# Routing's norms, logits and sigmoid moved into the penalty stage; the threshold search started ahead of the ranking

**Profile.** One profiled execution on the slowest core, in us unless ns is written; L12 is line 12 of the kernel. 1 busy time (PEld: TensorE's weight loads), 2 busy tenths in 40 slices (PEclk: granted clock), 3 DMA queues, 4 the chain that ended last, 5 costly groups with the idle time before them and its releaser, 6 DMA issues. The chain is left out here.

```text
span 833.0 us, 15810 instructions; the slowest of 8 cores (826.5 to 833.0 us)
## 1 busy us (share of the span) xinstructions
PE 642.8 (77%) x5976; PEld 414.2 (50%) x5976; DVE 514.8 (62%) x1685; ACT 423.5 (51%) x972; POOL 91.0 (11%) x123
## 2 busy tenths in 40 slices
PE   4768678753689999999999986686555588676885
PEld 2432222221447676666767662556444267544773
DVE  3769999968976666666766643665412545334642
ACT  1579999973335555555555530424232355334542
POOL 0000000014510000000000000101000422013310
PEclk9979988776789999999999999578555678767875
DMA  3200000000000000000000000200000100030000
GB/s 86 51 24 26 13 26 14 13 10 10 1 1 10 11 1 11 1 11 11 1 2 1 2 1 0 85 1 2 4 4 3 30 1 1 1 112 1 1 1 7
DMA packets 11627, 12.30 MB, mean 15 GB/s; under 512 B 4376, under 2 KB 8992, under 8 KB 11552
## 3 DMA queue, kind: packets, MB, share of 16 engines
q1 hardware_dynamic: 11552, 11.29, 4.6%
HBM read 11.16 MB, written 0.13 MB: 14 GB/s over the span
## 5 line engine op out<-in xcount | busy, mean ns | idle before, releaser
L901 ACT ACTIVATE prob<-prob,nmax 128x512 f32<-128x512 f32 (+7 forms) x128 | 97.7, 765 | 65.0 <-DVE nmax L830 65.0
L830 DVE CUSTOM_DVE_ANT_0 prob<-ps,pen 128x512 f32<-128x512 f32 (+7 forms) x128 | 90.6, 755 | 44.9 <-PE ps L751 44.9
L293 ACT ACTIVATE yT<-pen,cand 128x1024 bf16<-128x1024 f32 (+1 forms) x124 | 114.1, 923 | 0.8
L773 PE MATMUL ps<-ident,prob 128*128 128x128 f32 x576 | 81.1, 282 | 8.7 <-DVE pT L841 4.4
L841 DVE COPY pT<-ps 128x512 f32<-128x512 f32 (+1 forms) x104 | 66.1, 639 | 19.2 <-PE ps L773 17.5
L773 PEld LDWEIGHTS ps<-ident,prob 128*128 128x128 f32 x576 | 62.2, 142 | 26.4 <-issue 9.9
L319 DVE TENSOR_SCALAR_CACHE_REDUCE yT<-pen,cand 128x640 bf16<-128x640 f32 (+2 forms) x93 | 62.5, 697 | 0.4
L751 PE MATMUL ps<-kT,qT 64*128 64x512 f32 (+3 forms) x192 | 45.1, 596 | 20.3 <-DVE nmax L830 13.5
L567 PE MATMUL ps<-hid,pack 128*128 128x512 f32 x36 | 27.0, 842 | 32.6 <-DVE hid L478 32.6
L911 ACT ACTIVATE pT<-ps 128x512 f32<-128x512 f32 (+1 forms) x72 | 39.0, 552 | 14.0 <-PE ps L773 13.9
L1901 DVE CUSTOM_DVE_ANT_0 yT<-ps,band 128x192 f32<-128x192 f32 x48 | 17.1, 357 | 44.6 <-PE ps L1711 44.4
(11 more groups left out here) (365 smaller groups left out, 1308.0 us busy)
## 6 DMA issues: line engine op xcount, KB each, us to landing
pack<-in_packs SPq DMA_DIRECT2D x9, 256.0 KB, 2.6
wqkv<-in_wqkv SPq DMA_DIRECT2D x2, 768.0 KB, 6.1
srelu<-in_rope SPq DMA_DIRECT2D x2, 512.0 KB, 4.4
wst<-in_qkv_packs SPq DMA_DIRECT2D x4, 192.0 KB, 2.3
wqkv<-in_qkv_packs SPq DMA_DIRECT2D x4, 192.0 KB, 2.3
w<-in_w SPq DMA_DIRECT2D x2, 341.0 KB, 2.8
xp<-in_x SPq DMA_DIRECT2D x1, 512.0 KB, 4.1
wprojT<-in_wprojT SPq DMA_DIRECT2D x1, 512.0 KB
```

The source lines that it names most:

```text
L293: nc.scalar.activation(m.junk[:, joff(t):joff(t) + P * (t + 1)], m.pen[:, t, 0:P * (t + 1)], ACT.Sign, bias=m.candf[:, i:i + 1], scale=-1. ...
L773: ins = nc.tensor.transpose(o, src, m.ident[:])
L830: nc.vector.tensor_tensor_reduce(m.prob[:, n % 2 * 2 + h, at:at + w], m.psf[:, o:o + w], m.pen[:, t, 0:w], 1.0, 3.0e38, ALU.add, ALU.min, ...
L901: nc.scalar.activation(x, x, ACT.Exp, bias=m.nmax[:, q:q + 1], scale=-1.0, accum_out=m.esum[:, q:q + 1]).then_inc(probs_ready, 1)
```

**Old kernel.**

- time, median of 3 runs: 835.72 us (832.54 to 836.24)
- time of the profiled execution: 834.76 us
- its span, slowest core (core 2): 833.0 us
- spans of the eight cores: 826.5 to 833.0 us
- mean granted TensorE clock of the cores: 0.813 to 0.826 of full speed
- busy share, TensorE matmul / VectorE / ScalarE / GpSimd: 77% / 62% / 51% / 11%

**Reference program.**

```python
def _L0_attn_ref(x, W_attn, b_attn, W_proj, b_proj):          # x: layer norm of the input
    ...
    S = jnp.maximum(att[:, 0], 0.0)                           # head 0 alone
    keepS = (i[None, :] != 0) & (i[:, None] != i[None, :])
    S = jnp.where(keepS[None], S, 0.0)
    S_shifted = jnp.roll(S, 1, axis=-2).at[:, 0, :].set(0.0)
    FF = jnp.cumsum(S_shifted, axis=-2)                       # the penalty
    att = att - FF[:, None]
    ...
    sorted_idx = jnp.argsort(FF_mod, axis=-1)                 # keep the keys of lowest penalty
    eff_k = jnp.minimum(memory_budget - 1, i + 1)
    ...

def _L0_ffn_ref(x, gate_w, w_gate, w_up, w_down, sw_gate, sw_up, sw_down):
    ...
    logits = _l2norm(xf) @ _l2norm(gate_w).T                  # routing over 16 experts
    scores = jax.nn.sigmoid(logits)
    topk_scores, topk_idx = jax.lax.top_k(scores, K)          # K = 8
    topk_w = topk_scores / jnp.sum(topk_scores, axis=-1, keepdims=True)
    combine = jnp.sum(jax.nn.one_hot(topk_idx, E, dtype=xf.dtype) * topk_w[..., None], axis=1)
    ...
```

**Modification.** The tokens' squared norms and their root go to ScalarE's part of the penalty stage, ahead of the first relu. The logits go to TensorE behind the turn of tile 2, into bank 1 of PSUM. VectorE clamps and inverts the norms behind the scan of tile 2 and multiplies the logits behind that of tile 5. The sigmoid is the last instruction of ScalarE in the stage. In the experts stage VectorE sets the first candidates ahead of the ranking, ScalarE copies the transposed combination behind the counts of bit 0, and TensorE's two zeroing matmuls stand ahead of the wait for the weights.

```diff
 def penalty_stage(nc, m, loads):
+    LOGITS = m.ps[:, 1, 0:NT * E0]
...
             @block.tensor
                     turn(b)
+                    if b == 2:
+                        pe.wait_ge(gate_ready, 1)
+                        for t in range(NT):
+                            ins = nc.tensor.matmul(LOGITS[:, t * E0:(t + 1) * E0], m.xnT[:, t * P:(t + 1) * P],
+                                                   m.gateT[:, 0:E0], start=True, stop=True)
+                        ins.then_inc(logits_done, 1)
...
             @block.scalar
                 nc.scalar.activation(m.gate_sq, m.gateT[:], ACT.Square).then_inc(gate_sq, 1)
+                for t in range(NT):
+                    nc.scalar.activation(m.silu[:, t // 4, (t % 4) * P:(t % 4 + 1) * P], m.xn[:, t, :], ACT.Square,
+                                         accum_out=m.rs8[:, t:t + 1]).then_inc(token_sq, 1)
                 act.wait_ge(gate_ss, 1)
                 nc.scalar.activation(m.gate_sq, GATE, ACT.Sqrt).then_inc(gate_root, 1)
+                act.wait_ge(token_sq, NT)
+                nc.scalar.activation(m.rs8[:], m.rs8[:], ACT.Sqrt).then_inc(token_root, 1)
...
                     copy(b)
+                act.wait_ge(logits_ready, 1)
+                nc.scalar.activation(m.score[:, :, 0:E0], m.score[:, :, 0:E0], ACT.Sigmoid).then_inc(scores_ready, 1)
...
             @block.vector
                 for b in range(1, NT):
                     scan(b)
+                    if b == 2:
+                        dve.wait_ge(token_root, 1)
+                        token.link(nc.vector.tensor_scalar(m.rs8[:], m.rs8[:], 1e-12, None, ALU.max))
+                        token.link(nc.vector.reciprocal(m.rs8[:], m.rs8[:]))
                     hide_later(b - 1)
+                    if b == 5:
+                        dve.wait_ge(logits_done, 1)
+                        nc.vector.tensor_tensor(m.score[:, :, 0:E0], LOGITS.rearrange("p (t e) -> p t e", e=E0),
+                                                bcast(m.rs8[:].unsqueeze(2), P, NT, E0), ALU.mult).then_inc(logits_ready, 1)
                 hide_later(NT - 1)
...
 def experts_stage(nc, m, packs):
...
             @block.vector
                 ch = Chain(dve, dv)
-                dve.wait_ge(root_ready, 1)
-                ch.link(nc.vector.tensor_scalar(m.rs8[:], m.rs8[:], 1e-12, None, ALU.max))
-                ch.link(nc.vector.reciprocal(m.rs8[:], m.rs8[:]))
-                dve.wait_ge(logits_ready, NT)
-
-                nc.vector.tensor_tensor(m.score[:, :, 0:E0], m.ps[:, 0, 0:NT * E0].rearrange("p (t e) -> p t e", e=E0),
-                                        bcast(m.rs8[:].unsqueeze(2), P, NT, E0), ALU.mult).then_inc(topk_step, 1)
-                dve.wait_ge(scores_ready, 1)
+                sel.dve_start(dve)
                 for t in range(NT):
                     ch.add(nc.vector.max(m.top8[:, t, :], m.score[:, t, 0:E0]))
...
                                         ALU.mult).then_inc(topk_step, 1)
                 base = ch.n
-                sel.dve_start(dve)
...
             @block.scalar
-                for t in range(NT):
-                    nc.scalar.activation(m.silu[:, t // 4, (t % 4) * P:(t % 4 + 1) * P], m.xn[:, t, :], ACT.Square,
-                                         accum_out=m.rs8[:, t:t + 1]).then_inc(sq_ready, 1)
-                act.wait_ge(sq_ready, NT)
-                nc.scalar.activation(m.rs8[:], m.rs8[:], ACT.Sqrt).then_inc(root_ready, 1)
-                act.wait_ge(topk_step, 1)
-                nc.scalar.activation(m.score[:, :, 0:E0], m.score[:, :, 0:E0], ACT.Sigmoid).then_inc(scores_ready, 1)
...
                     sel.act_bit(act, bit)
+                    if bit == 0:
+                        take_combination()      # the two copies that stood ahead of bit 0
...
             @block.tensor
-                for t in range(NT):
-                    nc.tensor.matmul(m.ps[:, 0, t * E0:(t + 1) * E0], m.xnT[:, t * P:(t + 1) * P],
-                                     m.gateT[:, 0:E0], start=True, stop=True).then_inc(logits_ready, 1)
-                pe.wait_ge(topk_step, 2)
+                for half in range(2):
+                    nc.tensor.matmul(m.ps[:, 6 + half, :], m.zeros[:, 0:P], m.xnT[:, half * HALF:(half + 1) * HALF],
+                                     start=True, stop=False, skip_group_check=True)
+
+                pe.wait_ge(topk_step, 1)
...
-                for half in range(2):
-                    nc.tensor.matmul(m.ps[:, 6 + half, :], m.zeros[:, 0:P], m.xnT[:, half * HALF:(half + 1) * HALF],
-                                     start=True, stop=False, skip_group_check=True)
-
```

More of the change, by code:

```diff
@@ L139, in penalty_stage @@
     GATE = m.ps[:, 7, 0:E0]
+    LOGITS = m.ps[:, 1, 0:NT * E0]
     with signals(nc, "qk_done qk_ready att_done relu_ready cut_ready scanned first_zero turned pen_copied pen_ready ch "
-                     "gate_sq gate_ss gate_root") as (
+                     "gate_sq gate_ss gate_root gate_ready token_sq token_root token_step logits_done logits_ready scores_ready") as (
             qk_done, qk_ready, att_done, relu_ready, cut_ready, scanned, first_zero, turned, pen_copied, pen_ready, chs,
-            gate_sq, gate_ss, gate_root):
+            gate_sq, gate_ss, gate_root, gate_ready, token_sq, token_root, token_step, logits_done, logits_ready, scores_ready):
         sums = [m.prob[:, s, :] for s in range(2)]
@@ L253, in _ @@
                 ch.link(nc.vector.reciprocal(m.gate_sq, m.gate_sq))
-                ch.add(nc.vector.tensor_tensor(m.gateT[:], m.gateT[:], m.gate_sq, ALU.mult))
+                nc.vector.tensor_tensor(m.gateT[:], m.gateT[:], m.gate_sq, ALU.mult).then_inc(gate_ready, 1)
+                token = Chain(dve, token_step)
                 for b in range(1, NT):
                     scan(b)
+                    if b == 2:
+                        dve.wait_ge(token_root, 1)
+                        token.link(nc.vector.tensor_scalar(m.rs8[:], m.rs8[:], 1e-12, None, ALU.max))
+                        token.link(nc.vector.reciprocal(m.rs8[:], m.rs8[:]))
                     hide_later(b - 1)
+                    if b == 5:
+                        dve.wait_ge(logits_done, 1)
+                        nc.vector.tensor_tensor(m.score[:, :, 0:E0], LOGITS.rearrange("p (t e) -> p t e", e=E0),
+                                                bcast(m.rs8[:].unsqueeze(2), P, NT, E0), ALU.mult).then_inc(logits_ready, 1)
                 hide_later(NT - 1)
@@ L441, in experts_stage @@
 def experts_stage(nc, m, packs):
-    with signals(nc, "pack0 pack1 sq_ready root_ready dv logits_ready scores_ready topk_step combT_turned "
+    with signals(nc, "pack0 pack1 dv topk_step combT_turned "
                      "combT_ready gates_ready silu_ready hidden_ready used_pack out_done out_ready "
                      "select_step cand_act1 cand_act2 cand_dve1 cand_dve2 act_counted1 act_counted2") as (
-            pack0, pack1, sq_ready, root_ready, dv, logits_ready, scores_ready, topk_step, combT_turned,
+            pack0, pack1, dv, topk_step, combT_turned,
             combT_ready, gates_ready, silu_ready, hidden_ready, used_pack, out_done, out_ready,
@@ L514, in _, with take_combination @@
             def _(act):
-                for t in range(NT):
-                    nc.scalar.activation(m.silu[:, t // 4, (t % 4) * P:(t % 4 + 1) * P], m.xn[:, t, :], ACT.Square,
-                                         accum_out=m.rs8[:, t:t + 1]).then_inc(sq_ready, 1)
-                act.wait_ge(sq_ready, NT)
-                nc.scalar.activation(m.rs8[:], m.rs8[:], ACT.Sqrt).then_inc(root_ready, 1)
-                act.wait_ge(topk_step, 1)
-                nc.scalar.activation(m.score[:, :, 0:E0], m.score[:, :, 0:E0], ACT.Sigmoid).then_inc(scores_ready, 1)
-                for half in range(2):
-                    act.wait_ge(combT_turned, 4 * (half + 1))
-                    nc.scalar.activation(m.combT[0:E0 + 1, half * HALF:(half + 1) * HALF],
-                                         m.ps[0:E0 + 1, half, :], ACT.Copy).then_inc(combT_ready, 1)
+                def take_combination():
+                    for half in range(2):
+                        act.wait_ge(combT_turned, 4 * (half + 1))
+                        nc.scalar.activation(m.combT[0:E0 + 1, half * HALF:(half + 1) * HALF],
+                                             m.ps[0:E0 + 1, half, :], ACT.Copy).then_inc(combT_ready, 1)
                 def silu(n, half):
```

**Estimate beforehand.** The threshold search was taken to bound the kernel, behind a head that only waits. The second bit starting 4.7 us earlier, with the search's rate unchanged, gave 835.7 - 4.7 = 831.0 us, likely 827.5 to 835.5 us.

**Effect.** The kernel now needs 0.56% less time.

| | before | after |
|---|---|---|
| time, median | 835.48 us (11 runs) | 830.35 us (11 runs, 828.2 to 832.11) |
| ratio, 95% interval | | 0.9944 (0.9931 to 0.9957) |
| profiled execution / its span | 834.76 / 833.0 us | 829.35 / 827.6 us |
| spans of the eight cores | 826.5 to 833.0 us | 812.8 to 827.6 us |

The ratio is 4.7 us off 835.48 us, with an interval of 3.6 to 5.8 us; the two medians alone differ by 5.1 us.

A forecast was written before the change was run, and what follows sets the result against it.

The forecast's parts named there:

- The search bounds the stretch, and a head start stays: Threshold search: ScalarE busy 19.78 of 20 us, VectorE 19.15; its rate stays and what follows the stage moves up whole.
- The first bit is counted beside the ranking: Experts stage: ScalarE counts bit 0 while VectorE ranks; ranking takes 3.2 us, then the turns 1.9 us.
- The logits cost 1.8 us at the full clock: Penalty stage, TensorE: sixteen logit passes between two tiles' turns, 3.57 us at the low clock, estimated 1.8 us at full.
- Of these some 1.3 us reach the chain of scans: Penalty stage: of the logits' 1.8 us some 1.3 us reaches the scans; the stage ends about 2.6 us later.
- Table load and sigmoid stand bare behind the last copy: Penalty stage's end, ScalarE, before the barrier: about 1.6 us, of which the last VectorE instruction hides 0.3 us.
- The ranking starts 1.2 us sooner, the second bit 4.7 us sooner: Experts stage: ranking starts near 43.4 us instead of 44.62 us, the second bit near 49.2 us instead of 53.97 us.
- What the forecast gave as the change's first effect: Head ahead of the search: norms, logits and logits' product leave it; norms and logits took 3.57 us on TensorE.
- The way to slower: Penalty chain: low-clock logits hold later tiles by 3.6 us, expert matmuls shift, about 840 us; slower by over 0.5%: 0.09.

**Why the prediction was right, and which step missed.**

The main cause of the measured 4.7 us (ratio 0.9944, 0.9931 to 0.9957) is that ScalarE counts the search's first bit, 3.67 us of work, while VectorE ranks the experts' scores, instead of after the ranking, the turns (TensorE's transposes) and the copies of the weights. With the early start alone the kernel before came to 0.9951 (0.9935 to 0.9967), its second bit 3.81 us earlier. With the move of norms, logits and sigmoid alone it stood at 1.0004 (0.9979 to 1.0028), 0.36 us earlier. Times inside the kernel are medians of eight cores, counted from the first matmul of head 0's tile scores.

- *The search bounds the stretch, and a head start stays.* Right. From the second bit to the attention stage it is 128.31 us before and 128.29 us after. The 4.21 us at the second bit are 4.23 us at the attention stage.
- *The first bit is counted beside the ranking; ranking and turns keep their 3.2 and 1.9 us.* Right for the ranking: to the weights it is 3.20 us in both. The turns took 1.89 us on all eight cores before, and 1.05 to 1.89 us after, as TensorE's granted clock was back at full earlier. That gave 0.20 us that the forecast did not have.
- *The logits cost 1.8 us at the full clock.* Right: 1.86 us. The forecast put their 3.57 us in the kernel before down to the low clock after a pause. The clock was low there, but on the slowest core it had fallen at 38.97 us, 0.04 us after the last turn's end (38.93 us), when the pause had hardly begun.
- *Of these some 1.3 us reach the chain of scans (VectorE's running sums), and the stage ends 2.6 us later.* This is the step that missed. The penalty stage's own work grew by 2.23 us, not 1.3 us, in three terms. The passes in one piece held tile 3's turns back by 0.95 us, less than forecast. VectorE's clamp and inverse of the norms, which the sum had at nothing, held tile 3's scan back by 0.48 us. And 0.80 us came behind those turns, where the granted clock fell from full to half sooner: the four turns of tile 4 took 1.11 us instead of 0.66 us. With the passes in four parts between the turns of four tiles, the stage grew by only 0.50 us and the clock stayed at full for 20.5 us or more, as before. Of the 0.80 us, the part of VectorE's product of the logits (0.28 us) was not separated.
- *Table load and sigmoid stand bare behind the last copy, 1.6 us less 0.3 us.* Right: 1.30 us lay between the end of VectorE's last instruction and the sigmoid's end on the slowest core. The load took 1.28 us, and with it moved to an idle place early in the stage the ranking came 1.16 us and the second bit 1.36 us sooner. On this the Trainium skill, "ScalarE: Activation LUTs", section "What ACT_TABLE_LOAD costs", gives about 1.28 us for the load and 1.38 us more for a drain. The load agrees; the drain does not show here, as the sigmoid starts 1.30 us after the load starts (41.87 to 43.17 us). The same page of the Trainium skill, section "Table sets: the hidden batching unit", says that cheap functions such as relu and copy are in every set. The trace agrees: with the sigmoid's table loaded early, eight relus and eight copies ran on it without another load.
- *The ranking starts 1.2 us sooner, the second bit 4.7 us sooner.* The ranking started 0.34 us sooner, 0.9 us less than forecast, and this is the missed step above. The second bit started 4.21 us sooner, half a microsecond less than forecast: the forecast had 5.8 us from the ranking to the second bit, where it took 5.48 us, and this took back a part of the miss. That the forecast of 831.0 us lies so near to 830.35 us is in part luck. The inside of the kernel explains 4.2 us; from the start of the attention stage to the end, a core takes 644.4 to 650.8 us before and 636.2 to 648.1 us after, a spread wider than the head start, and no cause in the change was found for it.
- *What the forecast gave as the change's first effect* was taking routing out of the head. It is true that 5.05 us ahead of the ranking became 2.48 us, but 2.23 us of it came back in the penalty stage, so this half bought almost nothing. The sum held because it followed one event, the second bit's start, where the 3.67 us of the first bit outweigh what the penalty stage lost.
- *The way to slower* (logits at the low clock hold all tiles by 3.6 us) did not come: the logits ran at the full clock. But the clock did fall sooner behind them, 14.0 to 15.4 us after the first matmul of the tile scores, against 17.5 to 19.0 us before.

Not tried: logits in parts and the table early together; the norms' clamp and inverse at another place; and the three moves of the early start one by one (candidates, copies of the weights, zeroing matmuls).

**What to carry to other kernels.**

When a serial piece stands between two stages, ask first which engine idles beside it and has work that needs none of its results: starting that work earlier was worth 3.8 us here, while moving the piece itself into the stage ahead was worth 0.4 us. Work moved into a stage that is itself a chain between engines is free only in the waits that it fits: sixteen short passes in one piece held the chain by 0.95 us, and up to 0.80 us more was lost behind them at a lower clock; in four parts of 0.52 us they fitted almost wholly. The small instructions that move along count too: VectorE's clamp and inverse, 0.35 us together, started the next scan 0.48 us later. A table load that hid under other engines' work before can stand bare at its new place; one small activation in an earlier wait of ScalarE moved it, for 1.28 us of load and 0.20 us of work in time that was idle before.

**What the runs showed of the hardware.**

TensorE's granted clock fell from full (2.4 GHz) to half (1.2 GHz) sooner when the logits were put in one piece. In the penalty stage the full level lasted 20.5 us on all eight cores before and 17.1 us on all eight after. So it was with the sigmoid's table loaded early and with the early start left out, 17.1 us on all eight cores of each. On the slowest core of the kernel after the engine had no long pause ahead of the fall: it ran turns, then the logits for 1.86 us, the scores of tile 5 and the turns of tile 3, back to back. In four parts, the same passes left the full level at 20.5 us or more on all eight cores. The Trainium skill, "TensorE: Matmul & The Clock Gate", section "What's actually happening", says that the gate follows how busy the engine has been, and names these two levels; the trace agrees on the levels. It does not bear out busy time alone: on the slowest core TensorE was busy for 4.51 of the 4.60 us ahead of its fall (32.0 to 36.6 us), and before for 2.91 of the 4.90 us ahead of its later one (34.0 to 38.9 us). Why the one piece made the clock fall sooner stays open.
